# Moving the row gathers of a two-layer attention and mixture kernel, and the order of chunk 0's steps

## The chip, the cores and the metric

One core of one Trainium2 chip runs the whole program. The metric is the device time of one execution in microseconds (us); lower is better.

## The reference

2 x 1024 tokens of width 128 go through two layers. In each, the input is normalised, and an attention part and a mixture of experts are both computed from the normalised rows and added to it:

```python
xn = _layernorm(x)
x = x + _L0_attn_ref(xn, ...) + _L0_ffn_ref(xn, ...)   # softmax attention, 16 heads of 8; 64 experts, top 3, 64 places each
xn = _layernorm(x)
x = x + _L1_attn_ref(xn, ...) + _L1_ffn_ref(xn, ...)   # RWKV recurrence over time; 8 experts, top 2
```

The first mixture takes the rows of `xn` that chose an expert into 64 places of it (`buf[fe, pos] = xf[tok]`), runs `gelu(buf @ w1 + b1) @ w2 + b2` on them, and adds to each token its three results, each times its gate (`y[fe, pos] * gate`). The second computes all 8 experts for all tokens and weights them with two gates.

## The kernel before

**Tiles.** The 2048 tokens are 4 chunks of 512. The first attention runs as 128 tiles: a tile is 128 keys against one chunk's 512 queries in a group of 4 heads, so 8 tiles are one group (chunk and head group), 16 groups in all. For tile n TensorE computes the scores in two halves (`scores`, L1293), ScalarE takes their exponentials (`exps`, L545), and TensorE multiplies them with the values (`values`, L1307). At tile 8g VectorE copies group g-1 out of its bank (`evacuate`, L799, into `av_out`); TensorE transposes it a tile or so later (`tokens_out`, L1318), and VectorE divides by the sums (`divide`, L806 and L808). "Division g" is `divide(g)`; it adds one to the semaphore `ep_used`.

**The first mixture** lies between these tiles: from tile 32 on, a round of 4 pairs of experts every 6 tiles, 8 rounds (0 to 7), until tile 79. At the end of the round before, TensorE transposes the gathered rows (`slots_in`, L1329); in steps 0 and 1 follow the up products (`up`, L1341), each copied by VectorE to `h_rows` (`moe_h`, L893); in steps 3 to 5 these are transposed (L1353) and shifted (`moe_cols`, L901). The down products (`down`, L1363) of a round come in steps 2 and 3 of the next, behind four Gelu activations (L551, with a table load before and after), and VectorE adds the second shift (`moe_y`, L909). SyncE loads the weights of the next round as their places fall free (L282, L286, L293) and writes the results to `slot_out` in HBM (L315, L318).

**The gathers** are indirect DMAs that GpSimd issues. The slot gathers (L388) bring the rows of a round's 4 pairs from `xn_rows` to `ring_in`, four a round; those of round m/4 start when `bt_ps` says that the transposes of the round before have read the places. The token gathers (L397) bring each token's three results from `slot_out`: 4 tiles of tokens times 3, so 12 for a chunk, to `xn` for chunks 0 and 2 and to `y_rows` for 1 and 3. After each three, GpSimd waits until they have landed. VectorE combines chunks 0 and 1 (`combine`, L918), GpSimd itself chunks 2 and 3 (L406, L410).

**The second layer's first steps** for chunk 0 also lie between the tiles, from tile 92 on: head outputs transposed and multiplied (`attention_cols`, `attention_rows`, `attention_out`; L1402, L967, L1410), combination, normalisation (`x1_norm`, `x1_scale`; L930 to L960), its transposes (`normed`, L1416) and copy (`normed_cols`, L971), keys, values and receptance (L1421), gates, and the time recurrence (`time_mix...`, L1017 to L1055), in which GpSimd has four operations (`mix`, L417 to L424). After tile 127 the 8 experts of the second mixture run chunk by chunk (L1551, L607, L1560), VectorE accumulates them (L1063), and the steps of chunks 1 to 3 are set between them by `MIX_FROM`.

**What sets the order.** Everything is written out by hand: each engine has its own loop over the tiles, and `if n == ...` lines say behind which tile a step stands. An engine does its instructions in that order and waits at semaphores. `PAIRED` names the tiles at which both halves of the next scores are issued ahead of the values; `MIXED` are those of them that the second layer's steps need.

```python
            for m in range(NPAIR):
                if m >= RING and m % RING == 0:
                    pool.wait_ge(s["bt_ps"], m // RING)
```

Of the kernel before, what the change touches and what calls it, by code (L numbers as in the profile page):

```python
# [23 lines left out]
def build(nc, x_d, ln_w_d, ln_b_d, qkv_w_d, qkv_b_d, out_w_d, out_b_d, gate_w_d, gate_b_d, w1_d, b1_d, w2_d, b2_d,  # L24
# [50 lines left out]
        return sum(1 for at in DOWN if at + 1 < n)  # L75

    LATE = (9, 17, 22, 25, 27, 29, 30)
    MIXED = (94, 109, 111, 112, 118, 125)
    PAIRED = LATE + MIXED + tuple(range(MOE_FROM, MOE_END)) + (MOE_END + 2, MOE_END + 3)

    x_v = x_d.rearrange("b n d -> (b n) d").rearrange("(t p) d -> p t d", p=P)
# [4 lines left out]
    with ExitStack() as ctx:  # L86
# [244 lines left out]
        def _(pool):  # L331
# [53 lines left out]
            for m in range(NPAIR):  # L385
                if m >= RING and m % RING == 0:
                    pool.wait_ge(s["bt_ps"], m // RING)
                g.indirect_dma_start(ring_in[m % RING], None, xn_rows, bass.IndirectOffsetOnAxis(IDX[:, m:m + 1], 0),  # L388
                                     bounds_check=T - 1, oob_is_err=True).then_inc(ring_in_x[m % RING], 16)
            pool.wait_ge(s["y_out"], 16 * ROUNDS)  # L390

            def gather(c):
                for t in range(CH * c, CH * c + CH):
                    if t > CH * c:
                        pool.wait_ge(gathered[c], 16 * TOPK * (t - CH * c))
                    for k in range(TOPK):
                        g.indirect_dma_start(YGS[c % 2][:, t - CH * c, k, :], None, slot_out, bass.IndirectOffsetOnAxis(SLG[:, k, t:t + 1], 0),  # L397
                                             bounds_check=SLOTS - 1, oob_is_err=True).then_inc(gathered[c], 16)
# [24 lines left out]
                pool.wait_ge(s["d_exp"], 4 * c + 4)  # L423
                g.tensor_tensor(T1, F2, VX, ALU.mult).then_inc(s["pool_wkv"], 1)  # L424

            gather(0)
            pool.wait_ge(gathered[0], 16 * TOPK * CH)
            gather(1)
            mix(0)
            pool.wait_ge(s["first_combined"], 1)  # L430
            gather(2)
            combine(2)
            mix(1)
            pool.wait_ge(s["first_combined"], 2)
            gather(3)
            combine(3)
            mix(2)
            mix(3)
# [3 lines left out]
        def _(act):  # L442
# [130 lines left out]
            def gate_exps(c):  # L573
                act.wait_ge(s["l8_ready"], c + 1)
                a.activation(P8[:], L8[:], ACT.Exp).then_inc(s["p8_exp"], 1)
# [13 lines left out]
            def state_exps(c):  # L589
                act.wait_ge(s["d_ready"], 4 * c + 2)  # L590
                a.activation(D1, D1, ACT.Exp).then_inc(s["d_exp"], 1)
                act.wait_ge(s["pool_wkv"], 4 * c + 1)
                a.activation(D2, D2, ACT.Exp).then_inc(s["d_exp"], 1)
# [16 lines left out]
            for n in range(TILES):  # L610
                exps(n, DOWN.get(n - 1))
                if n == 6:
                    act.wait_ge(s["top_ready"], 1)
                    a.activation(GE[:], GE[:], ACT.Exp).then_inc(s["gexp_ready"], 1)
                if n == 113:
                    gate_exps(0)
                if n == 114:
                    receptance(0)
                if n == 115:
                    state_exps(0)  # L620
                if n == 118:
                    output_exps(0)
            relus(0, 0)
            for e in range(E1 * NC):
# [26 lines left out]
        def _(dve):  # L651
# [317 lines left out]
            def normed_cols(c):  # L969
                dve.wait_ge(s["xn2t_ps"], c + 1)  # L970
                v.tensor_copy(XN2T[:, c], ps[6][:]).then_inc(s["xn2t_sb"], 1)  # L971
# [106 lines left out]
            for n in range(TILES):  # L1078
                g, st = divmod(n, KT_TILES)
                G, step = moe_step(n)  # L1080
                if st == 0 and g:
                    evacuate(g - 1)
                if n == 8:
                    late_split(2, 0)
                if n in TOKENS:
                    divide(TOKENS[n] - 1)
                if n == 9:
                    slots()
                if n == 16:
                    slot_hots()  # L1090
                if n == 18:
                    late_cols(0, 2)
                    late_split(3, 1)
                    late_split(3, 0)
                if n == 22:
                    slot_tokens()
                if n == 25:
                    late_cols(1, 2)
                if n == 27:
                    late_cols(2, 3)  # L1100
                if n == 29:
                    late_cols(3, 3)
                    dve.wait_ge(s["late_sb"], 4)
                if n == 30:
                    shift_cols()
                if n == 31:
                    moe_in(0)
                if n - 1 in DOWN:
                    moe_y(DOWN[n - 1])
                if step == 0:  # L1110
                    moe_h(G, 0)
                if step == 1:
                    for i in (1, 2, 3):
                        moe_h(G, i)
                if step == 3:
                    moe_cols(G, 0)
                if step == 4:
                    moe_cols(G, 1)
                    moe_cols(G, 2)
                if step == 5:  # L1120
                    moe_cols(G, 3)
                    if G + 1 < ROUNDS:
                        moe_in(G + 1)
                if n == 93:
                    attention_rows(0)
                if n == 98:
                    combine(0)
                if n == 100:
                    x1_norm(0)
                if n == 102:  # L1130
                    x1_scale(0)
                if n == 106:
                    combine(1)
                if n == 107:
                    normed_cols(0)
                if n == 110:
                    gates_in(0)
                    keys(0)
                    time_mix(0)
                if n == 112:  # L1140
                    values_in(0)
                if n == 113:
                    gates(0)
                if n == 114:
                    time_mix_first(0)
                if n == 116:
                    gates_cols(0)
                    time_mix_states(0)
                if n == 117:
                    attention_rows(1)  # L1150
                if n == 119:
                    time_mix_out(0)
                if n == 120:
                    x1_norm(1)
                if n == 121:
                    x1_scale(1)
                if n == 122:
                    time_mix_end(0)
                if n == 124:
                    normed_cols(1)  # L1160
                if n == 126:
                    mixed(0)
            evacuate(NG - 1)
            divide(NG - 1)
# [28 lines left out]
        def _(pe):  # L1193
# [238 lines left out]
            def values_in(c):  # L1432
                pe.wait_ge(s["l8_ready"], c + 1)
                rvk(c, 5, 5)
# [70 lines left out]
            for n in range(TILES):  # L1505
                if n == MOE_FROM:
                    pe.wait_ge(s["late_sb"], 2 * (NC - EARLY))
                tile(n)
                if n == 9:
                    counts()  # L1510
                if n == 17:
                    late_turn(0)
                if n == 22:
                    invert()
                if n in (25, 27, 29):
                    late_turn((n - 23) // 2)
                if n == 30:
                    shifts()
                if n == 31:
                    slots_in(0)  # L1520
                if n == 92:
                    attention_cols(0)
                if n == 94:
                    attention_out(0)
                if n == 106:
                    normed(0)
                if n == 109:
                    keys_logits(0)
                if n == 111:
                    values_in(0)  # L1530
                if n == 112:
                    receptance(0)
                if n == 115:
                    gates_out(0)
                if n == 116:
                    attention_cols(1)
                if n == 118:
                    attention_out(1)
                if n == 123:
                    normed(1)  # L1540
                if n == 125:
                    finish(0)
            for half in range(2):
                values(TILES - 1, half)
# [67 lines left out]
```

## Time and profile before

| what | value |
|---|---|
| median of 3 runs | 553.66 us (550.09 to 556.97) |
| profiled execution | 548.89 us |
| its span, first to last instruction | 547.1 us |
| mean granted TensorE clock | 0.977 |
| busy: TensorE, ScalarE, VectorE, GpSimd | 487.5, 373.2, 305.6, 145.7 us |
| DMA | 50.01 MB, mean 91 GB/s |

The span is divided into engine busy times; an engine that is busy is not always the one that is waited for. In the order of time, a row names the instruction, its length, and in brackets how long its engine stood idle before it and what ended that. Weight loads of TensorE (PEld) run beside its products.

### The profile page before, as it was taken

What the parts mean: (1) busy time and instruction counts of PE and PEld (TensorE: products, weight loads), DVE (VectorE), ACT (ScalarE), POOL (GpSimd) and SP (SyncE); (2) the same over time, 40 slices, a digit from 0 to 9 for tenths busy, and PEclk for the clock granted to TensorE, in tenths of its full rate; (3) what the DMA queues carried; (4) which work ended last, traced back from release to release, by engine and by line L of the source; (5) the groups of instructions that cost most, each with busy time, mean ns of one, the idle gap of its engine ahead of it and who ended that gap; (6) DMA issues with size and microseconds to landing.
All of it is one profiled execution on the core that took longest, in us unless ns stands there. A gap on an engine that the chain in (4) does not pass through costs nothing.

```text
span 547.1 us, 11358 instructions
## 1 busy us (share of the span) xinstructions
PE 487.5 (89%) x4602; PEld 258.9 (47%) x4602; DVE 305.6 (56%) x814; ACT 373.2 (68%) x459; POOL 145.7 (27%) x133
## 2 busy tenths in 40 slices
PE   2974999998898998998998998998899999999996
PEld 1652223342364454454554232232267766766675
DVE  6699997533342433342431007249736984992993
ACT  2735888875878778878789888878844625643631
POOL 4049200302202202202000354414560655300300
PEclk9996799999999999999999899999999999998999
DMA  5200000384377869769632611100100020000000
GB/s 143 77 2 0 2 1 1 93 265 142 83 236 256 245 224 257 237 228 252 215 100 96 193 35 35 30 2 7 35 20 0 16 55 10 6 16 1 20 0 20
DMA packets 38540, 50.01 MB, mean 91 GB/s; under 512 B 3580, under 2 KB 20248, under 8 KB 38488
## 3 DMA queue, kind: packets, MB, share of 16 engines
q1 hardware_dynamic: 35524, 43.84, 24.4%
q0 software_dynamic: 2560, 5.25, 5.8%
q8 instruction: 37, 0.61, 0.4%
q10 hardware_dynamic: 404, 0.20, 0.1%
q14 instruction: 15, 0.12, 0.1%
HBM read 45.07 MB, written 4.19 MB: 90 GB/s over the span
## 4 chain that ended last, share of the span: by engine, by line
PE 59%; DVE 7%; ACT 6%; issue 3%; another core or an unknown queue 1%; DVEq 0%
PE bank L1307 14%; PE scores L1551 9%; PE bank L1560 9%; PE scores L1293 7%; PE bank L1341 5%; PE bank L1363 5%; ACT region_b L545 4%; PE bank L1353 4%; PE bank L1421 2%; DVE region_a L1052 2%; DVE base L1063 1%; PE bank L1318 1%; DVE h_rows L893 1%; PE bank L1455 1%
## 5 line engine op out<-in xcount | busy, mean ns | idle before, releaser
L545 ACT ACTIVATE region_b<-scores 128x1024 f32<-128x1024 f32 x256 | 244.5, 1037 | 65.5 <-PE scores L1293 63.2
L1307 PE MATMUL bank<-region_b 128*16 128x256 f32 x2048 | 148.1, 388 | 0.1
L1293 PE MATMUL scores<-region_b 32*128 32x512 f16 x512 | 83.1, 393 | 18.0 <-ACT region_b L545 15.4
L607 ACT ACTIVATE region_b<-scores,small_cols 128x512 f32<-128x512 f32 x64 | 43.6, 685 | 50.3 <-PE scores L1551 48.3
L388 POOL DMA_INDIRECT region_a<-xn_rows,slot_token x32 | 32.5, 1014 | 161.9 <-PE bank L1329 108.6
L1560 PEld LDWEIGHTS bank<-region_a,region_b 128*128 128x128 f32 x512 | 62.5, 193 | 15.5 <-issue 15.5
L1307 PEld LDWEIGHTS bank<-region_b 128*16 128x16 f32 x2048 | 41.6, 95 | 57.3 <-issue 41.9
L1293 PEld LDWEIGHTS scores<-region_b 32*128 32x128 f16 x512 | 20.6, 91 | 97.4 <-ACT region_b L545 63.6
L1560 PE MATMUL bank<-region_a,region_b 128*128 128x128 f32 x512 | 62.6, 276 | 0.0
L1551 PE MATMUL scores<-x_rows,region_a 128*128 128x512 f32 x128 | 62.2, 609 | 0.0
L1063 DVE SCALAR_TENSOR_TENSOR base<-bank,g,base 128x128 f32<-128x128 f32 x128 | 36.0, 344 | 28.7 <-PE bank L1560 28.3
L1341 PE MATMUL bank<-region_a,slots_io 128*64 128x512 f32 x128 | 32.8, 609 | 12.5 <-DVE h_rows L893 12.4
L397 POOL DMA_INDIRECT xn<-slot_out,slot_gather x24 | 24.5, 1021 | 72.4 <-DMA slot_out<-slots_io 51.6
L893 DVE COPY h_rows<-bank 128x512 f32<-128x512 f32 x32 | 21.5, 689 | 33.4 <-PE bank L1341 28.8
L799 DVE COPY av_out<-bank 128x512 f32<-128x512 f32 x16 | 11.1, 691 | 40.5 <-PE bank L1307 38.0
L1363 PE MATMUL bank<-region_a,xn 128*64 128x128 f32 x512 | 31.5, 276 | 0.5 <-issue 0.5
L1551 PEld LDWEIGHTS scores<-x_rows,region_a 128*128 128x128 f32 x128 | 22.6, 193 | 19.3 <-issue 18.9
L909 DVE TENSOR_TENSOR slots_io<-bank,region_a 128x512 f32<-128x512 f32 x8 | 5.5, 691 | 46.5 <-PE bank L1363 46.5
L1363 PEld LDWEIGHTS bank<-region_a,xn 128*64 128x64 f32 x512 | 27.6, 137 | 7.4 <-issue 7.4
L397 POOL DMA_INDIRECT y_rows<-slot_out,slot_gather x24 | 25.2, 1051 | 21.7 <-DMA y_rows<-slot_out,slot_gather 14.3
L901 DVE TENSOR_TENSOR xn<-bank,region_a 128x512 f32<-128x512 f32 x32 | 21.3, 688 | 15.6 <-PE bank L1353 15.6
L417 POOL TENSOR_TENSOR region_a<-region_a,h_rows 128x512 f32<-128x512 f32 x4 | 4.9, 1230 | 65.5 <-DVE h_rows L1022 65.5
(233 smaller groups left out, 574.0 us busy)
## 6 DMA issues: line engine op xcount, KB each, us to landing
region_a<-in_L_ffn_w SPq DMA_DIRECT2D x64, 512.0 KB, 4.7
region_a<-in_L_ffn_b SPq DMA_DIRECT2D x17, 128.0 KB
slot_out<-slots_io SPq DMA_DIRECT2D x8, 256.0 KB
region_a<-in_L_attn_x SPq DMA_DIRECT2D x4, 256.0 KB, 4.5
xn_rows<-xn SPq DMA_DIRECT2D x1, 1024.0 KB, 5.1
region_a<-in_L_ffn_W SPq DMA_DIRECT2D x1, 1024.0 KB
out<-base SPq DMA_DIRECT2D x4, 256.0 KB, 2.5
region_a<-xn_rows,slot_token POOLq DMA_INDIRECT x32, 4.9
```

Source lines behind the costliest of these rows:

```text
L388: g.indirect_dma_start(ring_in[m % RING], None, xn_rows, bass.IndirectOffsetOnAxis(IDX[:, m:m + 1], 0), bounds_check=T - 1, oob_is_err=Tru ...
L397: g.indirect_dma_start(YGS[c % 2][:, t - CH * c, k, :], None, slot_out, bass.IndirectOffsetOnAxis(SLG[:, k, t:t + 1], 0), bounds_check=SLO ...
L545: a.activation(PR[:, n % PBUF, 2 * h:2 * h + 2, :], S[:, 2 * h:2 * h + 2, :], ACT.Exp, scale=SCALE).then_inc(s["exp_done"], 1)
L607: a.activation(HS[:, e % 2, k], ps[2 * (e % 2) + k][:], ACT.Relu, bias=COL[:, HC1 * e + k:HC1 * e + k + 1]).then_inc(s["relu_done"], 1)
L893: v.tensor_copy(HB[:, i], ps[5 + i % 2][:]).then_inc(s["h_sb"], 1)
L1063: last = v.scalar_tensor_tensor(y, ps[4 + 3 * (e % 2)][:, D * t:D * t + D], G8[:, c, t, e:e + 1], y, ALU.mult, ALU.add)
L1293: last = mm(S[:, j], KT[head, hg, keys], QT[head, hg, BLK * c:BLK * c + BLK], start=True, stop=True)
L1307: last = mm(AV[32 * j:32 * j + VW, cols], VA[:, tile, HG * (g % NHG) + j, :], PR[:, st % PBUF, j, cols], start=(st == 0 and half == 0), st ...
L1341: last = mm(ps[5 + i % 2][CAP * e:CAP * e + CAP, :], BT[:, P * i + CAP * e:P * i + CAP * e + CAP], ring_w1[i][:, e, :], start=True, stop=True)
L1363: last = mm(ps[7][CAP * e:CAP * e + CAP, D * i:D * i + D], HTS[:, i, P * c + CAP * e:P * c + CAP * e + CAP], ring_w2[i][:, e, c, :], start ...
L1551: mm(ps[2 * (e % 2) + k][:], MW1[:, e, P * k:P * k + P], XN2T[:, c, :], start=True, stop=True).then_inc(s["up2"], 1)
L1560: last = mm(ps[4 + 3 * (e % 2)][:, D * t:D * t + D], HS[:, e % 2, k, P * t:P * t + P], MW2[:, e, k, :], start=(k == 0), stop=(k == HC1 - 1))
```

## The change

1. The slot gathers of a round wait for one thing more: `h_sb` must reach 4 for each round before, which is the last `h_rows` copy of the round that is running. In the program of time that puts them beside the next down products.
2. The token gathers are cut anew. `gather(c, first, last, group)` issues tiles first to last of a chunk without waits between them, and starts when division `group` is done (`ep_used`).
3. Chunk 0's steps of the second layer move: most to earlier tiles, nearer to each other; the combination of chunk 1 moves from tile 106 to 116; `MIXED` follows.

```diff
-    MIXED = (94, 109, 111, 112, 118, 125)
+    MIXED = (94, 106, 108, 109, 117, 126)
...
                 if m >= RING and m % RING == 0:
                     pool.wait_ge(s["bt_ps"], m // RING)
+                    pool.wait_ge(s["h_sb"], m)
...
-            def gather(c):
-                for t in range(CH * c, CH * c + CH):
-                    if t > CH * c:
-                        pool.wait_ge(gathered[c], 16 * TOPK * (t - CH * c))
+            def gather(c, first, last, group):
+
+                if group is not None:
+                    pool.wait_ge(s["ep_used"], group + 1)
+                for t in range(CH * c + first, CH * c + last):
                     for k in range(TOPK):
...
-            gather(0)
-            pool.wait_ge(gathered[0], 16 * TOPK * CH)
-            gather(1)
+            gather(0, 0, 1, None)
+            gather(0, 1, CH, 10)
+            gather(1, 0, CH - 1, 11)
+            gather(1, CH - 1, CH, 12)
             mix(0)
             pool.wait_ge(s["first_combined"], 1)
-            gather(2)
+            gather(2, 0, CH - 1, 14)
+            gather(2, CH - 1, CH, 15)
             combine(2)
             mix(1)
             pool.wait_ge(s["first_combined"], 2)
-            gather(3)
+            gather(3, 0, CH, None)
```

The tiles behind which chunk 0's steps stand, before and after: on VectorE `x1_norm` 100 to 99, `x1_scale` 102 to 100, `normed_cols` 107 to 104, keys with gates_in and `time_mix` 110 to 107, `values_in` 112 to 109, `gates` 113 to 110, `time_mix_first` 114 to 111, `gates_cols` 116 to 113, `time_mix_states` 116 to 114, `attention_rows(1)` 117 to 115, `combine(1)` 106 to 116, `time_mix_out` 119 to 118, `normed_cols(1)` 124 to 125, `mixed` 126 to 127. On TensorE `normed` 106 to 103, `keys_logits` 109 to 106, `values_in` 111 to 108, `receptance` 112 to 109, `gates_out` 115 to 112, chunk 1's `attention_cols` 116 to 113 and `attention_out` 118 to 117, `normed(1)` 123 to 124, `finish` 125 to 126. On ScalarE the exponentials move from 113 to 118 to 109 to 115.

GpSimd's row of work, from the last slot gathers to the token gathers of chunks 0 and 1 (`bt_ps`, `y_out`, `gathered0` and `gathered1` are semaphores), before:

```order
L388 DMA region_a<-xn_rows,slot_token 128x128 [waits bt_ps]
L388 DMA region_a<-xn_rows,slot_token 128x128 x3
L397 DMA xn<-slot_out,slot_gather 128x128 [waits y_out]
L397 DMA xn<-slot_out,slot_gather 128x128 x2
L397 DMA xn<-slot_out,slot_gather 128x128 [waits gathered0]
L397 DMA xn<-slot_out,slot_gather 128x128 x2
```

and after:

```order
L389 DMA region_a<-xn_rows,slot_token 128x128 [waits h_sb,bt_ps]
L389 DMA region_a<-xn_rows,slot_token 128x128 x3
L399 DMA xn<-slot_out,slot_gather 128x128 [waits y_out]
L399 DMA xn<-slot_out,slot_gather 128x128 x2
L399 DMA xn<-slot_out,slot_gather 128x128 [waits ep_used]
L399 DMA xn<-slot_out,slot_gather 128x128 x8
L399 DMA y_rows<-slot_out,slot_gather 128x128 [waits ep_used]
L399 DMA y_rows<-slot_out,slot_gather 128x128 x8
L399 DMA y_rows<-slot_out,slot_gather 128x128 [waits ep_used]
L399 DMA y_rows<-slot_out,slot_gather 128x128 x2
```

The slot gathers got the second wait; of the token gathers, threes with a wait for the landing between them became a three, two nines and a three, each behind a division.

VectorE's row between the copy of chunk 1's head outputs (`k_split`, tile 117, now 115) and the copy of group 14 (`av_out`, tile 120), before (`region_a` holds the recurrence's operands, `x1_ps` and `ot_ps` are TensorE's):

```order
L983 COPY xn<-bank 8x512 [waits gt_ps]
L1036 SCALAR_TENSOR_TENSOR h_rows<-region_a,h_rows 128x512 [waits d_exp]
L1038 SCALAR_TENSOR_TENSOR h_rows<-region_a,h_rows 128x512 [waits pool_wkv]
L967 COPY k_split<-bank 128x512 [waits x1_ps,ot_ps,dve_chain]
L1043 TENSOR_TENSOR region_a<-region_a,h_rows 128x512 [waits d_exp]
L1044 TENSOR_TENSOR region_a<-region_a,h_rows 128x512
```

and after, where group 13's copy (L803) stands just ahead of it:

```order
L803 COPY av_out<-bank 128x512 [waits ep_ps,av_done]
L810 RECIPROCAL norm<-bank 128x16 [waits ep_ps]
L812 TENSOR_TENSOR heads_out<-bank,norm 128x32 [waits dve_chain]
L812 TENSOR_TENSOR heads_out<-bank,norm 128x32 x3
L987 COPY xn<-bank 8x512 [waits gt_ps]
L1040 SCALAR_TENSOR_TENSOR h_rows<-region_a,h_rows 128x512 [waits d_exp]
L1042 SCALAR_TENSOR_TENSOR h_rows<-region_a,h_rows 128x512 [waits pool_wkv]
L971 COPY k_split<-bank 128x512 [waits x1_ps,ot_ps,dve_chain]
L922 SCALAR_TENSOR_TENSOR base<-y_rows,gates,base 128x128 [waits first_combined,gathered1]
L922 SCALAR_TENSOR_TENSOR base<-y_rows,gates,base 128x128 x3
```

The combination of chunk 1 (L918, now L922) came in between the recurrence's states and its outputs, and group 13's copy and division, which stood ahead of the gates and of `time_mix_first`, now stand behind them.

## Rows read from the trace of the kernel before

**Rows 1.** Busy time of the page: us, share of the span, instructions of each engine.
```profile
PE 487.5 (89%) x4602; PEld 258.9 (47%) x4602; DVE 305.6 (56%) x814; ACT 373.2 (68%) x459; POOL 145.7 (27%) x133
```

**Rows 2.** Table by stages: stretch, its length, busy us of each engine, granted clock, DMA.
```profile
157.75:261.81 104.06, 95.15 (x1117) 50.50 (x1118) 37.67 (x73) 81.93 (x90) 20.18 (x20) 1.00 0.79 241
261.81:281.20 19.39, 19.04 (x222) 10.03 (x224) 8.00 (x16) 16.28 (x18) 0.00 (x0) 1.00 0.43 138
328.66:403.26 74.60, 65.55 (x701) 23.33 (x700) 45.26 (x143) 59.40 (x66) 30.38 (x28) 1.00 0.09 22
```

**Rows 3.** Order of time, a round with gathers: start, length, engine, line, operation [idle before].
```profile
142.30 0.60 PE L1329 MATMUL bank<-ident,region_a 128*128 128x128 f32 x4
...
143.67 1.00 POOL L388 DMA_INDIRECT region_a<-xn_rows,slot_token  x1 [13.43 <-PE bank L1329]
...
145.27 0.69 DVE L893 COPY h_rows<-bank 128x512 f32<-128x512 f32 x1 [1.48 <-PE bank L1341]
...
146.56 1.94 PE L1341 MATMUL bank<-region_a,slots_io 128*64 128x512 f32 x8
...
147.61 1.01 POOL L388 DMA_INDIRECT region_a<-xn_rows,slot_token  x1 [0.30 <-issue]
...
149.36 1.29 DVE L893 COPY h_rows<-bank 128x512 f32<-128x512 f32 x2 [3.40 <-PE bank L1341]
...
150.20 1.08 PE L1341 MATMUL bank<-region_a,slots_io 128*64 128x512 f32 x4 [1.71 <-DVE h_rows L893]
```

**Rows 4.** Order of time, the round without slot gathers.
```profile
271.39 3.04 PE L1341 MATMUL bank<-region_a,slots_io 128*64 128x512 f32 x12
...
272.52 0.69 DVE L893 COPY h_rows<-bank 128x512 f32<-128x512 f32 x1 [1.73 <-PE bank L1341]
...
274.48 0.69 DVE L893 COPY h_rows<-bank 128x512 f32<-128x512 f32 x1 [0.41 <-PE bank L1341]
...
281.61 0.69 DVE L909 TENSOR_TENSOR slots_io<-bank,region_a 128x512 f32<-128x512 f32 x1 [6.44 <-PE bank L1363]
```

**Rows 5.** Order of time, round 0.
```profile
128.18 0.66 PE L1318 MATMUL bank<-ident,av_out 128*128 128x128 f32 x4
...
129.23 1.01 POOL L388 DMA_INDIRECT region_a<-xn_rows,slot_token  x1 [0.30 <-issue]
130.99 0.26 DVE L806 RECIPROCAL norm<-bank 128x16 f32<-128x16 f32 x1 [3.33 <-remote]
...
133.63 0.69 DVE L893 COPY h_rows<-bank 128x512 f32<-128x512 f32 x1 [0.67 <-PE bank L1341]
...
138.04 0.69 DVE L901 TENSOR_TENSOR xn<-bank,region_a 128x512 f32<-128x512 f32 x1 [3.72 <-PE bank L1353]
```

**Rows 6.** Order of time, a load of SyncE beside a VectorE instruction.
```profile
160.29 1.29 SPq L293 DMA_DIRECT2D region_a<-in_L_ffn_b  x2
160.32 0.26 DVE L806 RECIPROCAL norm<-bank 128x16 f32<-128x16 f32 x1 [1.21 <-PE bank L1318]
```

**Rows 7.** The slot gathers of one round (L388, 143 to 154): issue to landing.
```profile
DMA to landing us min/median/max: 4.9/5.0/5.1
```

**Rows 8.** Order of time by engine, tiles 93 to 98.
```profile
320.04 0.69 DVE L967 COPY k_split<-bank 128x512 f32<-128x512 f32 x1 [5.37 <-PE bank L1402]
...
323.93 1.16 PE L1410 MATMUL bank<-w_cols,k_split 128*128 128x128 f32 x8
...
332.62 1.01 POOL L397 DMA_INDIRECT y_rows<-slot_out,slot_gather  x1 [0.30 <-issue]
...
332.73 3.48 DVE L918 SCALAR_TENSOR_TENSOR base<-xn,gates,base 128x128 f32<-128x128 f32 x12
```

**Rows 9.** Order of time by engine, chunk 2's last gathers and what stands near them.
```profile
398.33 1.00 POOL L397 DMA_INDIRECT xn<-slot_out,slot_gather  x1 [2.24 <-DMA xn<-slot_out,slot_gather]
...
405.82 0.48 DVE L808 TENSOR_TENSOR heads_out<-bank,norm 128x32 f32<-128x32 f32 x4
...
421.49 1.09 POOL L417 TENSOR_TENSOR region_a<-region_a,h_rows 128x512 f32<-128x512 f32 x1 [11.09 <-DVE h_rows L1022]
```

More of the change, by code:

```diff
@@ L614, in _ @@
                     a.activation(GE[:], GE[:], ACT.Exp).then_inc(s["gexp_ready"], 1)
+                if n == 109:
+                    gate_exps(0)
+                if n == 111:
+                    receptance(0)
                 if n == 113:
-                    gate_exps(0)
-                if n == 114:
-                    receptance(0)
+                    state_exps(0)
                 if n == 115:
-                    state_exps(0)
-                if n == 118:
                     output_exps(0)
@@ L1127, in _ @@
                     combine(0)
+                if n == 99:
+                    x1_norm(0)
                 if n == 100:
-                    x1_norm(0)
-                if n == 102:
                     x1_scale(0)
-                if n == 106:
-                    combine(1)
+                if n == 104:
+                    normed_cols(0)
                 if n == 107:
-                    normed_cols(0)
-                if n == 110:
                     gates_in(0)
@@ L1139, in _ @@
                     time_mix(0)
-                if n == 112:
+                if n == 109:
                     values_in(0)
+                if n == 110:
+                    gates(0)
+                if n == 111:
+                    time_mix_first(0)
                 if n == 113:
-                    gates(0)
+                    gates_cols(0)
                 if n == 114:
-                    time_mix_first(0)
+                    time_mix_states(0)
+                if n == 115:
+                    attention_rows(1)
                 if n == 116:
[L1147 to L1151, printed above, removed]
+                    combine(1)
+                if n == 118:
                     time_mix_out(0)
@@ L1158, in _ @@
                     time_mix_end(0)
-                if n == 124:
+                if n == 125:
                     normed_cols(1)
-                if n == 126:
+                if n == 127:
                     mixed(0)
@@ L1524, in _ @@
                     attention_out(0)
+                if n == 103:
+                    normed(0)
                 if n == 106:
-                    normed(0)
+                    keys_logits(0)
+                if n == 108:
+                    values_in(0)
                 if n == 109:
-                    keys_logits(0)
-                if n == 111:
-                    values_in(0)
+                    receptance(0)
                 if n == 112:
-                    receptance(0)
-                if n == 115:
                     gates_out(0)
-                if n == 116:
+                if n == 113:
                     attention_cols(1)
-                if n == 118:
+                if n == 117:
                     attention_out(1)
-                if n == 123:
+                if n == 124:
                     normed(1)
-                if n == 125:
+                if n == 126:
                     finish(0)
```

## Prediction

> **What bounds the kernel now.** I read the busy shares first: TensorE 89%, ScalarE 68%, VectorE 56%, GpSimd 27% [rows 1]. The middle of the kernel is therefore a race of TensorE and ScalarE, and VectorE matters only where TensorE waits for one of its copies. So the next view is the table by stages, cut at the `moe_y` additions. Five rounds of the first mixture that issue slot gathers take 104.06 us, 20.81 each, with TensorE busy 19.03 of them; the next round, for which no gather is left to issue, takes 19.39 with TensorE busy 19.04 [rows 2]. The same TensorE work costs 1.42 us more. The order of time shows where. TensorE runs two up products at 146.56; the first is done about 1.1 later, and its copy to `h_rows` should start near 147.65. It starts at 149.36. TensorE, which needs that copy before the fourth up product, waits 1.71 us at 150.20 [rows 3]. In the round without gathers the pair runs at 271.39 and the copy at 272.52, 1.13 later and on time [rows 4]. GpSimd issued its fourth gather at 147.61 [rows 3], so the copy starts 1.75 after the start of the last gather. In round 0 the fourth gather is at 129.23 and VectorE's reciprocal, ready at 128.84, starts at 130.99: 1.76 after [rows 5]. Yet a copy at 145.27, during the second gather, is on time. I read this as a hold: a VectorE instruction that becomes ready late in a burst of four gathers stands until 1.75 after the last one's start.
>
> SyncE loads weights in the same rounds and could be the cause, as the round without gathers has no such loads either. Against it: at 160.29 SyncE begins to issue two loads, for 1.29 us, and a reciprocal starts beside it at 160.32 [rows 6].
>
> **Part 1: slot gathers beside the down products.** Nothing is added but a wait on `h_sb`; behind it on GpSimd stand the four gathers alone, and the slot transposes wait for them a round later. A gather starts 0.77 after its semaphore (transposes end 142.90, gather 143.67), and the fourth 3.94 after the first [rows 3]. The burst now starts 0.77 after the last `h_rows` copy, and the hold ends 0.77 + 3.94 + 1.75 = 6.46 us after that copy. VectorE's next need in a steady round is the `moe_y` addition: last copy ends at 275.17, addition at 281.61, 6.44 later [rows 4]. The cover is as long as the burst, to 0.02 us; where the 5.74 of a held round returned, it would fall 0.7 short, and this falls on an addition that TensorE doesn't wait for at once. So the gain is that of the round without gathers, 1.42 us, in the six rounds 1 to 6: 8.5 us. Its bounds are 0 (the hold has another cause) and 6 x 1.71 = 10.3.
>
> Round 0 is different, since no down product stands in it. There the last copy ends at 134.32 and VectorE's next addition is at 138.04, 3.72 later [rows 5]. Without the hold the reciprocal runs 2.1 earlier, and the last copy ends some 1.9 earlier, at 132.4; the new hold ends at 132.4 + 6.46 = 138.9, later than 138.04 by 0.8. TensorE can do the first of the hidden transposes meanwhile, and then waits. What was won is lost: I take 0, between -1 and +1.
>
> The gathers must land. They take 5.0 us from issue [rows 7], so the last is there 0.77 + 3.94 + 5.0 = 9.7 after the last copy. In round 0 the transposes that need them come 8.0 after it (134.32 to 142.30) [rows 3, 5], but from a copy 1.9 earlier and with transposes not earlier, by the above, which makes 9.9. In the others the addition comes 6.44 instead of 3.72 after the copy, which makes 10.7. It holds with 0.2 and 1.0 to spare. Weights: a round moves its bytes at 241 GB/s with the DMA engines 79% busy [rows 2]; 7% shorter rounds want 85%, which is still cover.
>
> **Part 2: token gathers in longer bursts.** The waits after each three gathers go, so chunk 0 issues 3, then 9 after division 10; chunk 1 issues 9 after division 11 and 3 after 12; chunk 2 9 after 14 and 3 after 15; chunk 3 12 in one. The first burst of 9 has a copy in its middle: VectorE finished division 10 at 320.04 - 5.37 = 314.67, and `attention_rows` copies at 320.04 for TensorE's product at 323.93 [rows 8]. The burst starts at 315.4 and its ninth gather at 325.9. Nothing in this trace shows nine gathers in a row. The nearest rows point two ways: in the four-gather burst a ready copy was held to the end, while the combination at 332.73, back to back and inside a burst of three, kept its 0.29 us pitch (12 in 3.48) [rows 8]: one gather of that burst started at 332.62. Below, the copy goes through a gap: 0. Above, it is held until 325.9 + 1.75 = 327.7, done at 328.4, and TensorE stands 4.4. Traffic of weights, which filled the four-gather bursts, is absent here, and all bursts of three here held nothing for longer than a gather; I take 0.5 us over all bursts, as a loss. Chunk 2's last three gathers now wait for the last division, which ended at 406.30, so the first starts near 407.1. Before, it started at 398.33, and the combination behind it was done at 421.49 - 11.09 = 410.40, 12.1 later. Now that is 419.1, and `mix(1)`, next on GpSimd, was not ready before 421.49 [rows 9]: covered, with 2.3 to spare. If that went, ScalarE's exponentials and with them the experts' products would start late by as much.
>
> **Part 3: chunk 0's steps drawn together.** No instruction is added or removed: normalisation, keys, values, gates and exponentials move one to five tiles up, the combination of chunk 1 moves from tile 106 to 116. In 328.66 to 403.26 TensorE is busy 65.55 of 74.60 [rows 2], so at most 9.05 can be won; each step's own TensorE work still delays the scores wherever it stands. On the other side the group-13 copy `av_out` of tile 112 now stands behind the gates and `time_mix_first`, some 5.3 us of VectorE work in two tiles of 2.3: a loss of up to 2. I take a gain of 1.0, near the small end.
>
> **Sum.** 8.5 + 0 - 0.5 + 1.0 = 9.0 us. The profiled execution took 548.89 us (span 547.1 and 1.8 around it), which gives 539.9. The median of the runs shown is 553.66, 0.9% above it; scaled, the gain is 9.1 and the forecast 544.6 us.
>
> **A rule that speaks against it.** The held copies read one PSUM bank and write SBUF. The Trainium skill (SBUF — State Buffer, "Who interferes with whom") says that a VectorE instruction with at most one SBUF input, outside the two-port modes, doesn't contend with GpSimd. By that rule the 1.7 us has another cause and moving the gathers moves nothing; the trace's alignment at 1.75 and 1.76 speaks against the rule, and nothing in the trace separates the two for certain.
>
> **Rivals.**
> 1. *Long bursts hold the copies between them.* The hold is real, and it lasts to the end of a burst of nine too. For: seven of seven four-gather bursts behave so. Against: bursts of three didn't. Price: 4.4 at the copy of tile 93, and as much again at chunk 1's normalised columns in the burst after division 14 (estimated as the first): 9.0 - 8.8 = 0.2 gained, 553.5 us.
> 2. *Slower: a burst shuts out even a busy VectorE from its fourth gather on.* Nine gathers then cost VectorE 6 x 1.31 + 0.8 = 8.7 us, twelve 12.6. In the burst after division 11 VectorE's combination and normalisation stand in the way; half of the 8.7, 4.4, I let reach TensorE. The twelve stand among the experts' accumulations, for which TensorE waits after two, so all 12.6 count. 4.4 + 4.4 + 4.4 + 12.6 = 25.8 lost, 9.0 won: 570.5 us. It decides from where more than nine of these 25.8 us come true. Against: back-to-back instructions show no hold in any burst of three.
> 3. *The gathers are not what holds the copy* (the SyncE loads or the copy's own form). For: the round without gathers has no loads either. Against: rows 6, and two different VectorE instructions freed at the same distance from the fourth gather. Then part 1 gives 0 and parts 2 and 3 0.5: 553.2 us.
> 4. *The new order of steps gives half of TensorE's idle 9.05.* 4.5 instead of 1.0: a gain of 12.5, 541.0 us.
>
> **How the numbers follow.** Forecast 0.55, rival 1 0.20, rival 2 0.07, rival 3 0.10, rival 4 0.08. A measurement of this kernel can tell about 2%, 11 us, from no change. The forecast's own spread is 3 us each way and reaches past 542.6 in three cases of ten: 0.55 x 0.3 + 0.08 is 0.25 for faster. Slower is rival 2 and a rest, 0.09. The rest is 0.66. The range goes from rival 4 with 3 us more, 538, to past rivals 1 and 3, 558; it leaves out rival 2.
>
> **What would show it.** Right: rounds 1 to 6 at 19.4 us, the second `h_rows` copy 1.1 after its pair of products, `moe_y` some 6.4 after the last copy, round 0 unchanged with its first addition behind the burst. Part 2: the copy of tile 93 within 1 us of its transposes. Wrong: rounds still at 20.8 (rival 3), a copy or a reciprocal that starts 1.75 after a ninth gather (rival 1), gaps in VectorE's chain beside the twelve gathers (rival 2).

## The result, and the profile after

The changed kernel is slower: ratio 1.028 to the kernel before, 95% interval 1.021 to 1.035; medians 575.8 and 554.2 us. (The ratio compares the fast runs of each kernel, the medians take all of them, and the profiled execution of after is among its shortest.) The forecast was 544.6, the range 538 to 558. The profiled execution of after took 566.03 us (span 564.3), 17.2 of span more than before.

Busy time of the page, after [rows 1]:

```profile
PE 499.7 (89%) x4602; PEld 261.8 (46%) x4602; DVE 307.5 (54%) x814; ACT 372.7 (66%) x459; POOL 146.5 (26%) x133
```

TensorE has the same 4602 instructions and is busy 12 us longer. The table by stages tells where; the first two rows answer to the rounds of [rows 2], the third and fourth are tiles 88 to 96 and 96 to 104:

```profile
156.30:262.74 106.44, 101.66 (x1117) 52.19 (x1118) 38.30 (x74) 81.26 (x91) 20.23 (x20) 1.00 0.73 236
262.74:283.31 20.57, 19.84 (x225) 10.36 (x226) 8.01 (x17) 17.46 (x20) 0.00 (x0) 1.00 0.42 131
...
310.60:337.16 26.56, 18.83 (x178) 6.67 (x178) 2.13 (x8) 15.62 (x17) 9.10 (x9) 0.81 0.14 38
337.16:362.85 25.69, 19.15 (x170) 4.97 (x168) 10.05 (x43) 15.60 (x17) 9.29 (x9) 0.73 0.10 24
```

A round with gathers takes 21.29 where it took 20.81, and the round behind them 20.57. Before it was 19.80, if both are cut at the additions: the second stretch of [rows 2] ends at 281.20, 0.41 ahead of the addition at 281.61 [rows 4]. Every eighth tile begins with a copy to `av_out`; laid beside each other, those copies give the bill in spans: 1.7 lost up to tile 88; 6.8 in tiles 88 to 96, which hold the first nine gathers; 8.0 in 96 to 104, with the second nine; 1.7 won in 104 to 120; 4.1 lost in 120 to 128, with the third nine; 1.6 won in the tail. Together these are the 17.2. The three stretches with bursts of nine lose 18.8, and the granted clock beside the first two is 0.81 and 0.73.

What stands there? First a round, in order of time:

```profile
166.47 3.04 PE L1346 MATMUL bank<-region_a,slots_io 128*64 128x512 f32 x12
...
167.60 0.69 DVE L897 COPY h_rows<-bank 128x512 f32<-128x512 f32 x1 [1.73 <-PE bank L1346]
...
174.24 0.39 PE L1298 MATMUL scores<-region_b 32*128 32x512 f16 x2 [0.32 <-issue]
...
175.02 1.01 POOL L389 DMA_INDIRECT region_a<-xn_rows,slot_token  x1 [0.30 <-issue]
...
176.86 1.94 ACT L549 ACTIVATE region_b<-scores 128x1024 f32<-128x1024 f32 x2 [2.68 <-remote]
...
177.70 0.69 DVE L913 TENSOR_TENSOR slots_io<-bank,region_a 128x512 f32<-128x512 f32 x1 [7.46 <-PE bank L1368]
```

The `h_rows` copy is on time, 1.13 after its products begin, as forecast. But the burst now ends at 175.02, and 1.84 later an exponential of ScalarE starts, after 2.68 idle, though the scores it reads should have been done at 174.63. The hold has moved with the burst, and it stands on another engine. VectorE's addition, at 177.70, comes 7.46 after its last copy, 1.0 later than the 6.44 of [rows 4]. Both engines wait for TensorE. Next the first burst of nine (first gather 315.08, last 325.61):

```profile
319.03 1.01 POOL L399 DMA_INDIRECT xn<-slot_out,slot_gather  x1 [0.30 <-issue]
...
323.62 0.69 DVE L971 COPY k_split<-bank 128x512 f32<-128x512 f32 x1 [9.31 <-remote]
323.67 1.02 ACT L549 ACTIVATE region_b<-scores 128x1024 f32<-128x1024 f32 x1 [3.27 <-remote]
...
325.61 1.01 POOL L399 DMA_INDIRECT xn<-slot_out,slot_gather  x1 [0.30 <-issue]
327.87 2.85 ACT L549 ACTIVATE region_b<-scores 128x1024 f32<-128x1024 f32 x3 [3.18 <-remote]
```

VectorE's copy of tile 93, which waits for TensorE's transposes of 318.69, and ScalarE stand together until 323.6, and ScalarE again until 327.87. In the second burst of nine ScalarE stands too, while VectorE has work of its own that waits for nobody. Its combination keeps the 0.29 pitch of [rows 8], but it ends at 343.95, ahead of the fourth gather. The normalisation behind it runs on beside the fourth to the seventh gather, to 349.79, with no gap of more than 0.05:

```profile
340.47 3.48 DVE L922 SCALAR_TENSOR_TENSOR base<-xn,gates,base 128x128 f32<-128x128 f32 x12
...
341.32 1.17 POOL L399 DMA_INDIRECT y_rows<-slot_out,slot_gather  x1 [14.70 <-DVE heads_out L812]
...
345.42 1.01 POOL L399 DMA_INDIRECT y_rows<-slot_out,slot_gather  x1 [0.30 <-issue]
...
348.68 1.11 DVE L964 TENSOR_SCALAR x_rows<-base,mean_var,rstd 128x128 f32<-128x128 f32 x4
...
351.36 1.02 ACT L549 ACTIVATE region_b<-scores 128x1024 f32<-128x1024 f32 x1 [3.32 <-remote]
```

So TensorE is the suspect. Its instructions in four stretches: attention with only chunk 0's first three gathers beside it, the same inside the first nine, and the experts' tail without and with its burst of twelve:

```profile
305.00:313.00 8.00, 7.39 (x89) 2.06 (x82) 0.69 (x1) 8.00 (x9) 3.03 (x3) 1.00 0.90 273
319.03:326.91 7.88, 2.74 (x25) 0.62 (x23) 0.69 (x1) 2.05 (x2) 6.07 (x6) 0.78 0.20 50
...
442.00:449.00 7.00, 7.00 (x43) 5.09 (x41) 6.89 (x12) 5.20 (x10) 4.55 (x4) 1.00 0.01 2
449.16:466.25 17.09, 16.09 (x97) 11.88 (x95) 16.64 (x40) 7.75 (x12) 13.44 (x12) 1.00 0.22 58
```

With weight loads, 171 instructions in 8.0 us (21.4 per us) fall to 48 in 7.88 (6.1 per us); in the tail 12.0 per us stay 11.2.

### The profile page after: what moved, and what is told of

It reads as the page before. It is cut to its first block, busy times and chain, and to the rows that moved or that the text cites. A ratio compares the mean times of both kernels' runs of the same rounds, so it can differ in the third digit from the quotient of the medians.

```text
span 564.3 us, 11366 instructions
## 1 busy us (share of the span) xinstructions
PE 499.7 (89%) x4602; PEld 261.8 (46%) x4602; DVE 307.5 (54%) x814; ACT 372.7 (66%) x459; POOL 146.5 (26%) x133
## 4 chain that ended last, share of the span: by engine, by line
PE 41%; ACT 18%; issue 7%; DVE 7%; another core or an unknown queue 4%; DMA 1%; POOL 0%; POOLq 0%; DVEq 0%
ACT region_b L549 11%; PE bank L1312 10%; PE bank L1565 7%; PE scores L1556 7%; PE scores L1298 6%; ACT xn L555 2%; PE bank L1358 2%; DVE base L1067 2%; PE bank L1346 2%; ACT L549 2%; ACT L555 2%; PE bank L1426 2%; PE bank L1323 1%; PE bank L1460 1%
## 5 line engine op out<-in xcount | busy, mean ns | idle before, releaser
L1312 PE MATMUL bank<-region_b 128*16 128x256 f32 x2048 | 152.1, 395 | 0.3
L1298 PE MATMUL scores<-region_b 32*128 32x512 f16 x512 | 88.8, 397 | 32.9 <-ACT region_b L549 19.7
L1556 PE MATMUL scores<-x_rows,region_a 128*128 128x512 f32 x128 | 60.9, 598 | 0.0
L803 DVE COPY av_out<-bank 128x512 f32<-128x512 f32 x16 | 11.1, 691 | 54.8 <-PE bank L1312 50.9
L1368 PE MATMUL bank<-region_a,xn 128*64 128x128 f32 x512 | 34.3, 276 | 3.2 <-issue 3.1
L1358 PE MATMUL bank<-ident,h_rows 128*128 128x128 f32 x128 | 21.3, 299 | 0.0
```

What stands on the lines that cost most here:

```text
L1298: last = mm(S[:, j], KT[head, hg, keys], QT[head, hg, BLK * c:BLK * c + BLK], start=True, stop=True)
L1312: last = mm(AV[32 * j:32 * j + VW, cols], VA[:, tile, HG * (g % NHG) + j, :], PR[:, st % PBUF, j, cols], start=(st == 0 and half == 0), st ...
L1358: last = tr(ps[5 + i % 2][:, P * c:P * c + P], cols[:, c, :], ident[:])
L1368: last = mm(ps[7][CAP * e:CAP * e + CAP, D * i:D * i + D], HTS[:, i, P * c + CAP * e:P * c + CAP * e + CAP], ring_w2[i][:, e, c, :], start ...
L1556: mm(ps[2 * (e % 2) + k][:], MW1[:, e, P * k:P * k + P], XN2T[:, c, :], start=True, stop=True).then_inc(s["up2"], 1)
```

## The experiments

Theories: T1, unpaced gathers (each issued as soon as the one before it allows) hold what comes from TensorE, whoever waits; T2, as predicted, they hold VectorE; T4, the moved steps cost the time. T5 to T10 are named where they enter. The ring is `ring_in`, which the slot gathers fill. m1 to m3 are programs of their own, each executed once. Ratios are to the kernel before, in brackets the 95% interval.

**e1, the ring's wait alone:** `+ pool.wait_ge(s["h_sb"], m)` in the kernel before.

> The kernel before with the ring's wait on the h_rows copies alone. Theory T1 (in a burst of four gathers it is the signals of TensorE that are held, whoever waits for them; moving the burst only moves who stands): rounds of 20.6 to 21.6 us as in the changed kernel, 0 to 2 us longer than before, ratio 1.000 to 1.004. Theory T2 (as predicted: only VectorE is held, and it is busy now): rounds of 19.4 us, 8 us shorter, ratio 0.985. Theory T4 (the gathers have nothing to do with it, the moved steps cost the time): as before, ratio 1.000.

Measured 1.004 [0.999, 1.008]; rounds of 21.33. The 8.5 us are not gained. The ratio alone would fit T4 as well; the longer rounds speak for T1.

**e2, the moved steps alone:** `MIXED`, the steps and `combine(1)` of the change; gathers as before.

> The kernel before with the moved steps of chunk 0 and combine(1) alone; gathers as before. T1: the steps gain the 1.7 us that tiles 104 to 120 gained in the changed kernel, ratio 0.995 to 1.000. T4 (the steps cost the time): 10 us or more longer, ratio 1.02. Predicted by me before: 1 us gained.

Measured 0.990 [0.984, 0.995]: 5.4 us won by medians; tiles 96 to 128 take 71.95 us, against 74.60 [rows 2]. That is more than I expected of them, and T4 falls.

**e3, tokens and steps:** the change without the ring's wait.

```diff
-                    pool.wait_ge(s["h_sb"], m)
```

> The changed kernel without the ring's wait: token gathers in unpaced bursts of 9 and 12 and the moved steps. T1: the three bursts of nine cost about 19 us, the steps and the tail give back some 3, so 14 to 17 us longer than before, ratio 1.025 to 1.031. T2 and the prediction: 0.5 us lost by the bursts, ratio 1.000. If the ring's wait is what costs: ratio 1.000 too.

Measured 1.041 [1.034, 1.049], 26 us above e2. Nearly all the loss is the token gathers'. That is more than the 19 I had read from the changed kernel: tiles 88 to 96 alone take 28.82 here and 17.87 in e2. My 1.025 to 1.031 was too low.

**e4, the landing of each three awaited again:** the change, with the wait of before inside `gather`.

```diff
                 for t in range(CH * c + first, CH * c + last):
+                    if t > CH * c:
+                        pool.wait_ge(gathered[c], 16 * TOPK * (t - CH * c))
```

> The changed kernel with a wait for the landing of each three token gathers restored; the ring's wait, the group waits and the steps stay. T1: a burst of three holds less than 0.9 us, so the 19 us of the three long bursts go, ratio 0.997 to 1.006. If it is the place of the gathers (between a division and the next copy) and not their number in flight that costs: ratio 1.02 or more. If only the steps cost: 1.02.

Measured 0.994 [0.990, 0.999]. Groups, places and steps are those of the change: the missing waits are the loss.

**m1, bursts beside chains of two engines** that wait for each other at every instruction.

> A kernel of its own, which computes none of the reference: chains of two engines that wait for each other at every instruction, and bursts of 1, 2, 3, 4, 6 and 9 indirect gathers (and paced ones) beside them. T1 (a burst of four or more holds what comes from TensorE): the chains TensorE-ScalarE and TensorE-VectorE stand 1.5 to 3.5 us at bursts of 4, 6 and 9, under 0.9 us at 1 to 3; the chain VectorE-ScalarE and the engines' own chains do not stand. T2 (only VectorE's instructions are held): TensorE-ScalarE does not stand. T5 (every signal between engines is held): VectorE-ScalarE stands as well. T6 (the gathers alone hold nothing, it takes the kernel's other traffic): nothing stands. By the number in flight, bursts of 3 or 2 with their landing awaited hold nothing, and two and two with 5 us between them nothing either.

Nothing stood anywhere: T6, against T1, T2 and T5 as put. Order of time in the burst of nine that starts at 103.45, then in the burst of nine beside TensorE and VectorE (299.21 to 309.73):

```profile
106.37 5.77 DVE L159 COPY copy_self<-bank_d 128x512 f32<-128x512 f32 x8
106.75 1.02 ACT L184 ACTIVATE exp_out<-scores 128x1024 f32<-128x1024 f32 x1 [0.70 <-PE scores L120]
...
110.21 1.02 ACT L184 ACTIVATE exp_out<-scores 128x1024 f32<-128x1024 f32 x1 [0.70 <-issue]
...
303.39 0.69 DVE L163 COPY copy_out<-bank_b 128x512 f32<-128x512 f32 x1 [2.17 <-PE bank_b L130]
306.25 0.69 DVE L163 COPY copy_out<-bank_b 128x512 f32<-128x512 f32 x1 [2.17 <-PE bank_b L130]
```

Each link waits the same 0.70 or 2.17 inside and outside the bursts. These chains keep TensorE busy for 35% (with ScalarE) and 71% (with VectorE) of the burst, with 2.3 and 1.3 instructions per us, the kernel at 90% with some 20. VectorE's own chain keeps its pitch: 8 copies in 5.77.

**m2, bursts beside the attention's own flow.**

> A kernel of its own, which computes none of the reference: the attention's own flow (two f16 scores matmuls with 32 rows, the exp of 128x1024, eight f32 matmuls with 16 columns of weights) with a burst of 4 and one of 9 gathers beside it, then the same flow with the values' matmuls replaced: by f32 ones with 128 columns of weights, by eight tiny ones, by one, and the first flow again with every gather reading one single row. T7 (what a burst holds is TensorE when it runs the attention's stream of many short matmuls at 90% busy): the first and last flow stand 1.5 to 2.5 us at the burst of 4 and 3 us twice at the burst of 9, the one with a single tiny matmul does not; 'tiny' tells the number of instructions from the data read ('wide'). T8 (it is something of the whole program: the size of its code, its other waits, the gathers' scattered rows): nothing stands in any of them, as in the first kernel of this kind.

Measured: reproduced, with no VectorE, no weights and no other traffic. ScalarE, in the first flow's burst of nine (31.70 to 42.22):

```profile
37.40 1.02 ACT L133 ACTIVATE probs<-scores 128x1024 f32<-128x1024 f32 x1 [1.10 <-PE scores L89]
41.65 1.02 ACT L133 ACTIVATE probs<-scores 128x1024 f32<-128x1024 f32 x1 [3.22 <-remote]
44.52 1.94 ACT L133 ACTIVATE probs<-scores 128x1024 f32<-128x1024 f32 x2 [1.85 <-PE scores L89]
```

With a first 0.30 this is 6.5 us lost; 5.7 were lost beside the tiny matmuls, some 3 beside the wide ones, none beside the single one (16 exponentials from 248.10 on without a gap), and with one single row read it was as bad (6.6). The burst of 4 held 0.8 and 1.1 us in the two flows of the attention, less than the 1.5 I had put lowest. T7 stands, T8 falls, and so does VectorE's part. What TensorE reads (`wide`) matters less than how many instructions it runs.

**m3, patterns and rates.** In `attention`, 20 TensorE instructions at each exponential.

> A kernel of its own, which computes none of the reference: the attention's flow (20 instructions of TensorE at each exp, weight loads counted) with bursts of 2, 3, 4, 6 and 12 gathers, with six in pairs and nine in threes (landing awaited between), four single ones, nine with two exps between one and the next, and four pairs with four exps between; then flows with 1, 3, 5 and 8 tiny matmuls at each exp (6, 10, 14, 20 instructions) with a burst of nine. T9 (beside unpaced gathers TensorE is fed only about 9.5 instructions per us, against the 21 that the attention asks for, once some 50 in store are used up): 2 and 3 lose under 0.3 us, 4 loses 0.5 to 1.2, 6 some 3, 12 some 9; singles, pairs and threes with landing awaited under 0.5 each; of the flows, 6 instructions lose nothing, 10 nothing or under 1 us, 14 some 2 to 3, 20 some 5. T10 (it is the number in flight, whatever TensorE runs, and the flow with few instructions was a matter of chance): the four flows lose alike.

Measured, as idle time of ScalarE added over the burst:

| gathers | lost, us | gathers | lost, us |
|---|---|---|---|
| 2 | 0 | pairs, landing awaited | 0 |
| 3 | 0.33 | threes, landing awaited | 1.05 in three gaps |
| 4 | 1.5 | nine, 2.06 apart, none awaited | 0 |
| 6 | 3.4 | four pairs, 4 exps between | 0 |
| 12 | 10.0 | four single, awaited | 0 |

Nine gathers beside 6, 10, 14 and 20 instructions: 0, 2.3, 4.1 and 6.0 us, with the short gaps of under 0.5 behind the stands, all at a granted clock of 0.50; the first stand came 7.6, 6.9 and 4.1 us after the first gather. Stages of the attention's flow (without gathers; the twelve, from the end of the second stand to the end of the last; the nine 2.06 apart):

```profile
191.61:207.61 16.00, 14.05 (x156) 3.46 (x152) 0.00 (x0) 15.12 (x16) 0.00 (x1) 1.00 0.00 1
213.46:224.97 11.51, 5.76 (x38) 0.90 (x38) 0.00 (x0) 3.06 (x3) 7.48 (x8) 0.54 0.17 50
403.49:420.92 17.43, 15.48 (x172) 3.81 (x170) 0.00 (x0) 16.29 (x18) 9.06 (x9) 1.00 0.11 31
```

19.3 TensorE instructions per us without gathers, 6.6 inside the twelve, 19.6 with nine spaced. T9 stands in kind, T10 falls; T9's 9.5 per us was too high a figure, and 6.1 to 6.6 is what the windows show. The flow of 10, for which I had under 1 us, lost 2.3, and the threes lost more than 0.5. The pitch decides here, not an awaited landing.

**e6, ring in awaited pairs:** e2, and after a round's second gather

```diff
+                if m % RING == 1:
+                    for i in range(2):
+                        pool.wait_ge(ring_in_x[i], 16 * (m // RING + 1))
```

> The kernel before with the moved steps (as e2) and the ring's gathers at their old place in pairs, the first pair's landing awaited before the second. T1 and T2 alike, if it is the number in flight: the hold of 1.4 us in each of seven rounds goes, 7 to 10 us shorter than e2: ratio 0.970 to 0.977 to before. If it is the place and not the number in flight: as e2, 0.990. If a pair holds as well as a four: 0.99 to 1.01.

Measured 0.968 [0.961, 0.975], 539.6 us. Same place as before, rounds of 19.68 (the five of [rows 2]: 98.38 in place of 104.06):

```profile
163.21 1.01 POOL L388 DMA_INDIRECT region_a<-xn_rows,slot_token  x1 [0.30 <-issue]
...
165.90 0.69 DVE L896 COPY h_rows<-bank 128x512 f32<-128x512 f32 x1 [1.72 <-PE bank L1345]
...
167.17 1.01 POOL L388 DMA_INDIRECT region_a<-xn_rows,slot_token  x1 [2.95 <-DMA region_a<-xn_rows,slot_token]
```

The loads of SyncE are all there, so rival 3's loads are out.

**e7, token bursts of at most six:** e3, with one landing awaited in each chunk.

> As e3 (ring as before, steps moved, token gathers at the group waits) with one landing wait in each chunk, so that its twelve come as bursts of at most six in place of nine or twelve. T1, with the hold growing with the number in flight: about half of the 26 us that lie between e2 and e3, ratio 1.01 to 1.02. If only the length of nine decides: 0.99. If any burst over three costs as nine does: 1.04.

Measured 1.025 [1.018, 1.032]: between e2 and e3, nearer to e3 and above my 1.01 to 1.02.

**e9, token gathers in awaited pairs:** e6, and in `gather` a wait for the landing before each third, fifth and so on.

> As e6 (moved steps, ring in awaited pairs), and the token gathers in awaited pairs too, in place of threes. T9: a three still holds 0.3 to 0.9 us beside the attention, a pair nothing, so 16 bursts win 2 to 6 us beside e6: ratio 0.957 to 0.964. If threes cost nothing: as e6, 0.968; if the longer way to the last landing (30 us for a chunk in place of 25) delays a combine: 0.97 or more.

Measured 0.969 [0.963, 0.976]: no better than e6, a miss. That doesn't show that threes cost nothing. In the profiled runs tiles 88 to 96 take 17.41 here and 18.26 in e6, 0.85 won, but tiles 96 to 104 take 21.77 against 16.76. Chunk 0's last gather comes later, the combination waits for it, and TensorE for the rows:

```profile
327.82 3.49 DVE L922 SCALAR_TENSOR_TENSOR base<-xn,gates,base 128x128 f32<-128x128 f32 x12 [5.09 <-DMA xn<-slot_out,slot_gather]
...
337.01 1.11 PE L1421 MATMUL bank<-ident,x_rows 128*128 128x128 f32 x4 [4.34 <-DVE x_rows L964]
```

**e10, the change with the number bounded:** e4, and the ring's wait only before a round's third gather.

```diff
                 if m >= RING and m % RING == 0:
                     pool.wait_ge(s["bt_ps"], m // RING)
-                    pool.wait_ge(s["h_sb"], m)
+                if m >= RING and m % RING == 2:
+                    pool.wait_ge(s["h_sb"], m - 2)
```

> The change itself with the number in flight bounded: token gathers at the group waits with the landing of each three awaited (as e4), and the ring's four as two at the old place and two beside the down products, with no landing wait. T9: 0.967 to 0.975, as e6, since two gathers use up less than TensorE has in store, at either place. If the place beside the down products is bad whatever the number: 0.985 or more.

Measured 0.969 [0.962, 0.977], 542.8 us, rounds of 19.67 (117.99 for six). Beside the down products two gathers hold nothing: the place is good, the four in a row were not.

**e12, the change with all gathers spaced:** after each, `link(g.memset(MPRE[:], 0.0))` on a tile no longer read.

> The changed kernel, its bursts of nine and twelve and its four beside the down products kept whole and with no landing awaited, but after each gather GpSimd fills a tile that is no longer used (of 1024 bf16 a row), so that the gathers start about 2 us apart in place of 1.31. T9, with the pitch as what matters (as in the flow where nine gathers 2.06 us apart held nothing): ratio 0.966 to 0.978. If it is the length of the burst or the number without a landing awaited: 1.02 to 1.03 as the changed kernel; if the spacing is too short (under 1.8 us): between the two.

Measured 1.098 [1.092, 1.104]: a miss, for a reason of its own. The fill took 0.97 and the gathers stood 2.75 apart, so that the ring's last landed too late (the same in each round):

```profile
201.44 1.09 PE L1337 MATMUL bank<-ident,region_a 128*128 128x128 f32 x4 [4.68 <-DMA region_a<-xn_rows,slot_token]
...
354.98:372.00 17.02, 16.21 (x178) 5.61 (x176) 2.13 (x8) 15.19 (x17) 11.51 (x13) 1.00 0.16 43
```

The second row is tiles 88 to 96 with the gathers of the first nine spaced: 17.02 us in place of 26.56. There the spacing did what it should; behind it, TensorE waited 9.98 for the combination of chunk 0.

**e13, the ring spaced at its old place:** e2, with a fill half as long after each of a round's first three gathers.

> As e2 (moved steps, everything else as before), and after each of a round's first three gathers GpSimd fills half of the unused tile, with no landing awaited, so that the four start about 2.3 us apart at their old place, where the last has landed long before it is wanted. T9 with the pitch as what matters: rounds of 19.8 us as in e6, ratio 0.966 to 0.975. If it is the number without a landing awaited, not the pitch: rounds of 20.8 us, 0.990 as e2.

Measured 0.979 [0.969, 0.988]; in the profiled run the pitch is 2.32 and the rounds as in e6:

```profile
158.50:256.70 98.20, 96.79 (x1117) 50.97 (x1118) 38.21 (x74) 81.51 (x90) 28.36 (x35) 1.00 0.82 255
```

98.20 for five rounds, 19.64 each, four gathers, none awaited. In the kernel, too, the pitch is enough. Its ratio lies just above my 0.966 to 0.975; the rounds decide.

## Why the prediction was wrong

**The step that failed** is in the first part: "I read this as a hold: a VectorE instruction that becomes ready late in a burst of four gathers stands until 1.75 after the last one's start." The time was right, the engine wrong. What came late was TensorE, which the trace doesn't show directly, since its matmuls' ends are modelled. In [rows 3] the modelled end of the product was taken for a fact and the copy blamed. m2 and m3 show the hold with VectorE idle; in m3 it ended 1.85 us after the fourth gather (107.46 and 109.31). Each conclusion hung on it:

- **Part 1**, 8.5 won: measured 1.004 with e1, some 2 us lost. I looked for a stretch where VectorE is idle; there TensorE has its down products, and the hold came back on ScalarE. The term was mis-sized too. The round of 19.39 was cut 0.41 short; cut at its addition, it is 19.80. A round with gathers then costs 1.01 more, not 1.42, and six of them 6.1, not 8.5. The rounds can be had, though by other means: with bounded gathers e6 takes 118.17 us for the six that take 123.86 before (five with gathers, one without), 5.7 won, and reaches their start 2.6 earlier.
- **Part 2**, 0.5 lost: measured 26 (e3 over e2). Of the two rows that pointed two ways, I took the one of VectorE's back-to-back chain, which a hold of TensorE doesn't touch. The upper bound, one copy held for 4.4, was too low too: the cost grows with the burst, 1.5, 3.4 and 10.0 for 4, 6 and 12, and beside the long bursts the granted clock is lower: in after, the same 178 instructions of tiles 88 to 96 keep TensorE busy 18.83 at 0.81, in e2 16.58 at 1.00.
- **Part 3**, 1.0 won: measured 5.4 (e2), nearer to rival 4. Of the 9.05 of idle time in [rows 2], 2.65 went in tiles 96 to 128. Tiles 88 to 96 add 1.9, though no moved step stands there: the granted clock was 0.91 before and is 1.00 in e2, and why isn't shown. The moved steps are worth more than I gave them; the sign was right.
- **Rival 2** came nearest in time (570.5) by a wrong mechanism: it priced the twelve in the tail at 12.6, which cost nothing, and VectorE's chain in the second nine, which went on beside the fourth to the seventh gather. What it had right is that a long burst's cost grows with the burst. **Rival 1** saw the copy of tile 93 held, and priced it too low: 4.4, where tiles 88 to 96 lost 6.8, and 8.7 over e2 (26.56 and 17.87).
- **The rule** of the Trainium skill (SBUF — State Buffer, "Who interferes with whom") that such a VectorE instruction doesn't contend with GpSimd agrees with m1, where VectorE's own chain of such copies kept its pitch beside nine gathers (8 in 5.77). I weighed 1.75 and 1.76 against it, and they spoke of something else.

**What stays open** is how gathers starve TensorE. The counts show that it executes fewer instructions per us, not what it lacks. The refill of its instructions seems the obvious way. The queue of instructions carried 36 packets, 0.59 MB, in after, 16 KB each; in the burst of nine, 315 to 329, it carried none (one between 345 and 355), so no late packet is seen to end the stands of the first nine. The Trainium skill (Runtime: NRT & Kernel Launch, "Instruction fetch mechanics") says that instructions come in blocks of 16 KiB over a DMA queue of their own; the size agrees, and the stands remain unexplained by it. Nor is it shown why the tail, with 11.2 instructions per us beside twelve gathers, loses nothing, where a flow of 10 per exponential lost 2.3.

## What to carry to other kernels

An engine that waits is a witness, not the culprit: before moving a burst away from it, look whether others that wait for the same engine stand too, and at that engine's instructions per us. Indirect gathers beside a TensorE that runs many short instructions are issued in twos or threes, or some 2.3 us apart, and not in longer rows at 1.31; and what is spaced or awaited must still land in time, as e12 and e9 show. The cheap test is to cut the burst in two where it stands: with the same steps that took the ratio from 0.990 to 0.968, while moving it whole won nothing (e1, 1.004).

## What I had not expected of the hardware

A row of indirect gathers 1.31 us apart takes TensorE, in the attention's flow, from 19.3 (m3) or 21.4 (after) instructions per us down to 6.6 or 6.1, from about the fourth gather until 1.8 to 2.9 us after the last one's start; nine at 2.06 us cost nothing. Chains of engines with few instructions, and VectorE's own chain of copies, didn't notice them at all (m1).
